# Swapping the attention-output sum and the row minimum on VectorE in a software-pipelined attention and MLP block

### Which function is being tuned?

```python
h = _layernorm(x) * (1 + ca) + sa
x = x + ga * attn(h)          # ga, gb: gates with a magnitude of at least 0.25
h = _layernorm(x) * (1 + cb) + sb
x = x + gb * ffn(h)

# attn, light branch: windows of W = 64, keys of the window and its two neighbours
sim = einsum('bhnid,bhnjd->bhnij', qw * scale, kk)
sim = where(valid, sim, neg)
lo = einsum('bhnij,bhnjd->bhnid', softmax(sim), vv)
light_out = merge_heads(lo) @ wo_l
# attn, heavy branch: the top 256 tokens by two routing scores
hsim = einsum('bhid,bhjd->bhij', hq * scale, hk)
ho = einsum('bhij,bhjd->bhid', softmax(hsim), hv)
heavy_out = zeros_like(x).at[iq].set(merge_heads(ho) @ wo_h * sq)
return light_out + heavy_out

# ffn
h = square(relu(x @ W_fc.T)); y = h @ W_proj.T
# five steps of mem = 0.9 * mem + y - reset, spk = mem > 1; the mean of the spikes is returned
```

### Which lines change?

VectorE executes its instructions in program order. In each position, the call of `copy_out` for slot n-2 moves ahead of the call of `minimum` for slot n+2. Nothing is added or removed, and the waits of both stay as they are.

```diff
@@ -1659,10 +1659,10 @@
                     n = SLOTS * b + s
                     if not (last and s + 1 >= SLOTS):
                         invert(n + 1, slot_at(s + 1, last))
+                    if not (first and s < 2):
+                        copy_out(n - 2, slot_at(s - 2, last))
                     if not (last and s + 2 >= SLOTS):
                         minimum(n + 2, slot_at(s + 2, last))
-                    if not (first and s < 2):
-                        copy_out(n - 2, slot_at(s - 2, last))
                     for u in slot_units(s, first, last):
                         unit(segment, b, u)
                     stages(segment, b, s, first, last)
```

### What did one profiled run look like?

The page is one execution under the profiler, slowest core; times in us unless marked ns, Lnnn a source line. Parts: engine busy times, 40 slices in busy tenths (PEclk is TensorE's granted clock), DMA queues, the critical chain, the costliest instruction groups (busy, mean ns, idle before and its releaser), DMA issues.

```text
span 875.1 us, 23219 instructions
## 1 busy us (share of the span) xinstructions
PE 810.9 (93%) x8722; PEld 615.6 (70%) x8722; DVE 605.9 (69%) x1913; ACT 612.8 (70%) x1744; POOL 212.9 (24%) x267
## 2 busy tenths in 40 slices
PE   5877799999999999999999999999999999989886
PEld 2445567687767877678777877678777876768676
DVE  4787855885678756886668857886668766453665
ACT  3456767788578866788578866788578876588633
POOL 3213031112522132212432132212431033100343
PEclk8978999999999999999999999999999999999999
DMA  8410110200131012200131012200031011200110
GB/s 310 161 43 13 63 55 8 85 3 25 37 98 50 7 44 68 92 1 27 37 98 50 2 46 70 92 1 26 26 109 49 3 33 48 78 15 2 40 29 25
DMA packets 32846, 45.31 MB, mean 52 GB/s; under 512 B 3304, under 2 KB 28144, under 8 KB 32512
## 3 DMA queue, kind: packets, MB, share of 16 engines
q1 hardware_dynamic: 29616, 37.53, 13.1%
q0 software_dynamic: 2304, 6.29, 2.3%
q10 hardware_dynamic: 816, 0.00, 0.0%
HBM read 32.52 MB, written 14.97 MB: 54 GB/s over the span
## 4 chain that ended last, share of the span: by engine, by line
PE 74%; DVE 13%; ACT 3%; DMA 3%; issue 3%; another core or an unknown queue 2%; POOL 1%; SPq 0%; DVEq 0%; POOLq 0%; ACTq 0%
PE ps_unit L1080 29%; PE ps_y L1212 11%; PE ps_turned L1265 6%; PE ps_unit L1138 5%; PE ps_scores L1239 4%; PE ps_turned L1287 4%; PE ps_turned L1302 4%; PE ps_unit L1143 4%; PE ps_scores L1248 3%; DVE row_min L1537 1%; ACT probs L989 1%; DVE spikes L1529 1%; DMA hn<-routed_out 1%; DVE loT L1554 1%
## 5 line engine op out<-in xcount | busy, mean ns | idle before, releaser
L989 ACT ACTIVATE probs<-ps_scores,row_min 128x192 f32<-128x192 f32 (+2 forms) x384 | 161.3, 425 | 98.2 <-DVE row_min L1537 53.0
L999 ACT ACTIVATE probs<-probs,row_inv 128x192 f32<-128x192 f32 (+2 forms) x384 | 155.5, 456 | 0.0
L1537 DVE TENSOR_REDUCE row_min<-ps_scores 128x2 f32<-128x512 f32 (+1 forms) x128 | 78.4, 612 | 51.3 <-PE ps_scores L1248 21.7
L1080 PE MATMUL ps_unit<-xT,wqkv 128*128 128x512 f32 x384 | 107.2, 416 | 5.4 <-ACT late L946 1.4
L1265 PEld LDWEIGHTS ps_turned<-ident,probs 64*128 64x128 f32 x1280 | 56.3, 139 | 79.4 <-issue 73.1
L1212 PE MATMUL ps_y<-wprojT,hid_parts 128*128 128x256 f32 x768 | 106.0, 286 | 0.5 <-DVE hid_parts L1604 0.3
L1212 PEld LDWEIGHTS ps_y<-wprojT,hid_parts 128*128 128x128 f32 x768 | 97.0, 189 | 12.1 <-issue 6.1
L1265 PE MATMUL ps_turned<-ident,probs 64*128 64x64 f32 x1280 | 81.4, 238 | 25.4 <-DVE loT L1554 17.2
L1080 PE MATMUL ps_unit<-h_parts,wfcT 128*128 128x512 f32 x336 | 91.9, 406 | 0.6
L1080 PEld LDWEIGHTS ps_unit<-xT,wqkv 128*128 128x128 f32 x384 | 70.2, 193 | 31.7 <-issue 11.3
L1010 ACT ACTIVATE probsT<-ps_turned 128x384 f32<-128x384 f32 x128 | 61.8, 482 | 20.5 <-PE ps_turned L1292 18.9
(11 more groups left out here) (181 smaller groups left out, 1592.7 us busy)
## 6 DMA issues: line engine op xcount, KB each, us to landing
xa<-in_L_attn_x SPq DMA_DIRECT2D x8, 512.0 KB, 4.2
normed_rows<-hn SPq DMA_DIRECT2D x8, 512.0 KB, 2.9
lx<-in_L_attn_x SPq DMA_DIRECT2D x8, 512.0 KB, 4.0
out_x<-spikes SPq DMA_DIRECT2D x16, 256.0 KB, 2.2
hn<-routed_out SPq DMA_DIRECT2D x7, 512.0 KB, 4.0
routed_out<-zero_rows SPq DMA_DIRECT2D x14, 256.0 KB, 4.2
full<-mod_rows SPq DMA_DIRECT2D x7, 256.0 KB, 4.3
gate_a<-mod_rows SPq DMA_DIRECT2D x8, 128.0 KB, 3.9
```

What stands on the lines that cost most here:

```text
L989: ins = act.activation(probs[:, probs_buffer(n), probs_columns(s, part)], ps_scores[:, part, lo:hi], ACT.Exp, bias=row_min[:, n % 3, part: ...
L999: ins = act.activation(rows, rows, ACT.Identity, scale=row_inv[:, n % 3, part:part + 1])
L1080: ins = pe.matmul(ps, w(wi, k, w_cols), a(ai, k, a_cols), start=(n == 0), stop=(n == 3 * KD - 1))
L1537: ins = dve.tensor_reduce(row_min[:, n % 3, :], ps_scores[:, :, lo:hi], AX.X, ALU.min)
```

### How fast was the old version?

| | |
|---|---|
| time, median of 3 runs | 876.97 us (876.13 to 877.19) |
| profiled execution: time | 876.88 us |
| profiled execution: span | 875.1 us |
| TensorE matmuls busy | 810.9 us (93%) |
| TensorE weight loads busy | 615.6 us (70%) |
| VectorE busy | 605.9 us (69%) |
| ScalarE busy | 612.8 us (70%) |
| GpSimd busy | 212.9 us (24%) |
| chain that ended last, by engine | TensorE 74%, VectorE 13%, ScalarE 3%, DMA 3%, issue 3% |

### Did it help?

Run time went up by 9.1%.

| | before | after |
|---|---|---|
| time, median | 877.08 us (8 runs) | 956.65 us (955.74 to 958.71, 8 runs) |
| ratio after / before | | 1.0912, 95% interval 1.0899 to 1.0924 |
| span of the profiled execution | 875.1 us | 954.1 us |
| TensorE / VectorE / ScalarE busy | 810.9 / 605.9 / 612.8 us | 844.3 / 607.7 / 607.2 us |
| chain that ended last: TensorE / VectorE / ScalarE | 74% / 13% / 3% | 25% / 18% / 34% |

The swap made the kernel 9.1% slower, by 79.6 us; 900 us had been forecast, with 882 to 925 as the range. The ratio goes by the fast runs, and one of the eight runs before, at 1971.42 us, isn't among them.

What follows compares the result with a forecast made beforehand. The prediction took a ring of engines as the bound, TensorE nearly always busy and ScalarE close behind. 33 us of idle less 9 us gained gave +24 us, 901 us; it predicted 900 us, between 882 and 925.

Steps and rivals of the forecast that it cites:

- The direction and the mechanism: On VectorE the sum waits for ScalarE's copy and delays the minimum; exponential some 1.1 us later; slower, chance 0.84.
- ring of four engines: Where the change acts, four engines wait for each other once per slot; TensorE nearly always busy, ScalarE close behind.
- the 60 slots: Slots where ScalarE, not the minimum, was late: 60 x 1.1 = 66 us of idle time enters ScalarE.
- the share of the idle time that reaches the end: Half of ScalarE's 66 us of added idle counted on the path, 33 us.
- the other 132 slots: Slots where the exponential already waited for the minimum: delay nearer 0.42 us, mostly falling where ScalarE has time.
- scores and transposes run one to two slots ahead: Reason given for counting only half of ScalarE's 66 us of idle on the path, 33 us.
- the 2.3 us: ScalarE's spare time from 390 to 410 us, where it works 17.69 of 20 us, over four or five slots.
- The gain: The earlier sum shortens the waits of 17 transposes, 17.2 us in all, by the minimum's 0.53 us each: 9 us.

### Why was the prediction wrong, and what the loss is made of?

**The direction and the mechanism held.** The prediction was that the sum, which must wait for ScalarE's copy of the turned probabilities, would hold the row minimum behind it, since VectorE works in program order, and that the exponential would start some 1.1 us later than it had. The trace after shows it: the copy began at 525.38 us and ended at 525.85, the sum ran from 525.94 (0.42 us), the minimum from 526.28 (0.55 us), the exponential from 526.87. That is 1.49 us after the start of the copy, where it had been 0.37 us, so 1.12 us later. The minimum's own scores were hardly ever what it waited for (3.5 us in the whole span after), and still it started behind the sum in each slot. The table at the head of the page TensorE: Matmul & The Clock Gate of the Trainium skill calls the queues of ScalarE and VectorE strictly first in, first out. The trace agrees. The prediction spoke of a ring of four engines; the steps of a slot run on three, TensorE, VectorE and ScalarE.

**The main cause** is that the swap ties the minimum to ScalarE's copy, and so makes one chain of what ran side by side: copy, sum, minimum, exponential, next scores. ScalarE's wait for the minimum grew from 96.0 us in 132 slots to 226.7 us in all 192, by 130.7 us, and the kernel's time by 79.6 us. With the order of before and only that wait put on the minimum, the kernel took 912.98 us, 36.5 us of loss; with only a delay of 0.40 us ahead of the minimum and no wait, 899.01 us, 22.5 us. With the swap, the wait alone and the delay alone ScalarE's wait for the minimum grew by 130.7, 62.9 and 33.8 us, and the loss is 0.61, 0.58 and 0.67 of that; VectorE's own wait for the copy changed by +123.7, +94.4 and -5.8 us, and the loss doesn't go with it. Neither the wait nor the delay alone makes the swap's 79.6 us, nor do they in sum (59.0 us): a slot has room for some lateness, and the two together use it up. In the 60 slots in which the exponential had not waited for the minimum before, it waited 6.9 us in all with the delay alone, 41.1 us with the wait alone and 65.0 us with the swap (sums of timeline rows). A further sign is on TensorE: its weight loads for the scores of one form waited 25.8 us for the exponential with the swap, and 1.0 us with the wait alone.

**The step that failed is the share of the idle time that reaches the end.** The prediction took the 60 slots in which the exponential had not waited for the minimum at 1.1 us each, 66 us, and counted half of it, 33 us; the delay of the other 132 slots, at 0.42 us each 55 us, it put at nothing. The idle time was about right: the exponential's wait grew by 65.0 us in the 60 slots (1.08 us each) and by 65.4 us in the 132 (0.50 us each). But more of it reached the end. By the timeline rows, the time from one slot's exponential to the next grew by 54.6 us in front of the 60 and by 22.6 us in front of the 132, where 33 and 0 us had been put. In all 79.6 us of loss stand against 130.7 us of added idle, 61%, and the forecast's 33 of 121 us are 27%.

The prediction's reasons were that scores and transposes run one to two slots ahead and that ScalarE has time in the 132 slots. But TensorE's weight loads for the scores came to wait 33.5 us for the exponential (1.0 us before), and the 2.3 us that the prediction itself found free on ScalarE in four or five slots are some 0.5 us a slot, less than half of 1.1 us. In a steady iteration ScalarE works 74.75 of 99.58 us, which leaves 24.8 us; 24 slots with 1.02 us of idle between copy and exponential would be 24.5 us, by this estimate nearly all of the room, and ScalarE's other waits come on top. The loss lies mainly where ScalarE also has MLP chunks to evict: in one iteration, the eight slots with such evictions account for 6.6 of the 9.4 us that its 23 stretches from copy to copy grew by. One of them took 4.02 us before (from 480.45 us) and 5.16 us after (from 525.38 us).

**Putting work into ScalarE's idle gave back some 60%.** With ScalarE's normalisation of slot n+1 moved between the copy and the exponential the swap cost 28.3 us (916.86 against 888.60 us with the same move alone), and with the normalisation of slot n there, one slot older, 33.0 us (917.61 against 884.61 us). So 47 to 51 of the 79.6 us came back when ScalarE had work there. The remaining 28 to 33 us aren't shown to have another cause, for the gap was not filled: ScalarE still waited 38.0 us for the minimum in the first pair (3.6 us without the swap) and 122.5 us in the second (53.9 us without). The exponential also still comes 1.02 us after the copy, and VectorE still waits for the copy ahead of the sum, 91 us in all in either kernel with the swap. Which of these holds the remainder, and how much of it is the clock, was not separated.

**The gain was overrated.** The prediction set 9 us against the loss, for 17 transposes that had waited 17.2 us in all for the sum and would each save the minimum's 0.53 us. After the change 22 of them waited 14.9 us, so the gain is about 2 us: the sum waits for the copy in any case, and a sum that is first in line behind a late copy is no earlier than one that is second behind a minimum that is already done.

**The clock was not in the prediction at all.** It takes a part of each steady iteration, which went from 99.58 to 109.20 us: an estimated 1.7 us of these 9.6 us (read from two neighbouring iterations of one kernel, 103.54 us at a granted clock of 1.00 and 105.26 us at 0.98). Over the span the mean granted clock was 0.979 before and 0.958 after; (1 - 0.958) x 954.1 less (1 - 0.979) x 875.1 gives 22 us as an estimate of the most that it can hold of the 79.6 us.

### What carries over to other kernels?

In a queue that works in order, put first the instruction whose inputs are ready first: an instruction with a late input takes its wait along to all that stand behind it, and here the minimum behind it was what ScalarE, and through ScalarE TensorE, needed next. To price an order, follow the ring that the moved wait closes (here copy, sum, minimum, exponential, scores) and add its fixed idle to the busy time of each engine in one iteration. That sum is a floor and not a forecast: for ScalarE it gives 74.75 + 24.5 = 99.3 us here, and 109.20 us were measured, but it shows that an engine that is 70% busy over the span may have no more room than that. Lateness that a slot absorbs once isn't absorbed twice, so two small delays can cost more than their sum (36.5 and 22.5 us apart, 79.6 us with the swap, which has both).

### What was not expected of the hardware?

TensorE's clock fell once in each of the four steady iterations of the swapped kernel whose windows were read (mean 0.98, before 1.00). In the iteration that began at 481.65 us, TensorE stood idle 1.78 us for a late copy of ScalarE, and about 2 us after it had resumed the granted clock was 0.57 on average over 4 us, with 0.50, the 1.2 GHz level, in the middle. The timeline rows of the kernel after and its windows (busy time of PE, PEld, DVE, ACT, POOL, then the granted clock of TensorE):

```profile
540.25 0.35 PE L1192 MATMUL ps_unit<-tokens,late 128*128 128x2 bf16 x8 [1.78 <-ACT late L946]
...
541.79 2.57 PE L1212 MATMUL ps_y<-wprojT,hid_parts 128*128 128x256 f32 x12
```

```profile
540.20:542.00 1.80, 1.75 (x39) 1.29 (x40) 1.25 (x8) 1.77 (x4) 0.00 (x0) 1.00 0.03 9
542.00:546.00 4.00, 4.00 (x17) 3.63 (x17) 2.74 (x12) 1.89 (x7) 0.00 (x0) 0.57 0.00 0
546.00:549.00 3.00, 3.00 (x44) 2.29 (x43) 0.09 (x1) 2.54 (x5) 0.00 (x0) 1.00 0.00 0
```

The 12 matmuls at 541.79 took 2.57 us; the same group took 1.60 us at 525.57, at the full clock. What such a fall costs can be read from the kernel with the swap in which ScalarE's normalisation of slot n+1 stands between the copy and the exponential, where two neighbouring iterations of the same program differ by it:

```profile
358.04:461.58 103.54, 98.30 (x1077) 74.79 (x1077) 72.89 (x234) 76.65 (x215) 25.50 (x30) 1.00 0.14 45
461.58:566.84 105.26, 99.97 (x1077) 75.80 (x1077) 72.99 (x234) 76.67 (x215) 25.55 (x30) 0.98 0.14 44
```

It is 1.72 us, nearly all of it in TensorE's busy time (98.30 to 99.97 us). That the swap's waits cause the fall is not shown. In the second of these iterations the fall came right behind two idle stretches of TensorE, of 0.99 and 1.08 us (until 550.25 and 552.39 us); the first iteration has the same two, of 0.98 and 1.08 us, and its clock stayed at 1.00. And with the normalisation of slot n behind the copy and no swap, one of four steady iterations had a fall as well (mean 0.98, 101.80 us against 100.16 to 100.21 us in the others).
